# A four-layer graph network on one core: input products made four pairs of row blocks ahead, their sums parked in the next pair's tile

### What is the reference?

```python
deg = jnp.maximum((adj != 0).astype(jnp.float32).sum(-1), 1.0)
h = jnp.maximum(_layernorm(x, axis=-1), 0.0)
# layer 0
A = adj + jnp.eye(N, dtype=adj.dtype)
deg = A.sum(axis=1)
dinv = jnp.where(deg > 0, jax.lax.rsqrt(deg), 0.0)
A = A * dinv[:, None] * dinv[None, :]
R = x[:SIZE_U] @ weightr
D = x[SIZE_U:] @ weightd
h = jnp.concatenate([R, D], axis=0)
x = x + leaky_relu(A @ h + bias, 0.01)
# layers 1 to 3: h = relu(layernorm(x)), then x = x + act((norm(adj) @ h) @ W + b)
```

### Which lines change?

Four things go together. `x` pairs 0 and 1 and the input weights are loaded ahead of the first tile of `adj`, pairs 2 to 4 between the first tiles. ScalarE copies the transposes of pairs 0 and 1 before its first `convert`, those of pairs 2, 3 and 4 after tiles 1, 2 and 3, and from then on those of pair i+3 where it had copied pair i. TensorE makes the input product of pair i+4 where it had made that of pair i+1. VectorE copies each product out of PSUM (`park_y0`, 128x512 f32) into the two tiles of `g` of the next pair, which hold nothing yet, and `weigh` reads it from there; only the last pair is read from PSUM. The degree part of `weigh` is a function of its own. The doubled identity is made by ScalarE in place of GpSimd. The plan of partial sums (`bursts`) is the same list of steps.

```diff
+LEAD = 4
...
-        x_pairs = slots[:, 1:3]
         park_y0 = slots[:, 0].rearrange("p a c -> p (a c)")
         w_in = slots[:, 3:5].rearrange("p w k n -> p (w k n)").bitcast(F16) \
             .rearrange("p (w s k n) -> p w s k n", w=2, s=2, k=KT)
-        hT = slots[:, 5].rearrange("p a c -> p (a c)").bitcast(F16) \
-            .rearrange("p (s k b n) -> p s k b n", s=2, k=KT, b=2)
+        def hT_of(i):
+            first = part(6 * CW, KT * C) if i == 1 else slots[:, 5].rearrange("p a c -> p (a c)")
+            return first.bitcast(F16).rearrange("p (s k b n) -> p s k b n", s=2, k=KT, b=2)
+        def x_pair(i):
+            return slots[:, 0 if i == 2 else 1 + i % 2]
+        def y0_parked_at(i):
+            return g[:, 2 * i + 2:2 * i + 4].rearrange("p j h c -> p (j h c)").bitcast(F32)
...
+        def bank_in(i):
+            return partial_bank if i == 1 else input_bank
...
-            sp.dma_start(x_pairs[:, 0], x_in_pairs[0]).then_inc(x_pair_in[0], 16)
+            for i in range(2):
+                sp.dma_start(x_pair(i), x_in_pairs[i]).then_inc(x_pair_in[i], 16)
+            for i, w in enumerate((wr, wd)):
+                sp.dma_start(w_in_raw[:, i], w.rearrange("(k p) n -> p k n", p=P)).then_inc(w_in_loaded, 16)
             for k in range(2 * T):
                 if k >= STAGES:
                     sp.wait_ge(a8_made, k + 1 - STAGES)
                 sp.dma_start(stage[:, k % STAGES, :],
                              adj[(k // 2) * P:(k // 2 + 1) * P, (k % 2) * (N // 2):(k % 2 + 1) * (N // 2)]) \
                     .then_inc(stage_in[k % STAGES], 16)
-                if k == 0:
-                    for i, w in enumerate((wr, wd)):
-                        sp.dma_start(w_in_raw[:, i], w.rearrange("(k p) n -> p k n", p=P)).then_inc(w_in_loaded, 16)
-                if k == 2:
-                    sp.dma_start(x_pairs[:, 1], x_in_pairs[1]).then_inc(x_pair_in[1], 16)
+                if k == 1:
+                    sp.dma_start(x_pair(2), x_in_pairs[2]).then_inc(x_pair_in[2], 16)
+                if k in (2, 4):
+                    sp.wait_ge(hT_copied, 2)
+                    i = 3 if k == 2 else 4
+                    sp.dma_start(x_pair(i), x_in_pairs[i]).then_inc(x_pair_in[i % 2], 16)
...
-            rsqrt_var(0)
+            pool.wait_ge(power_made, 1)
+            for i in range(3):
+                rsqrt_var(i)
+            pool.wait_ge(ident2_made, 1)
             for j in range(T):
-                if j > 0 and j % 2 == 0 and j // 2 + 1 < T // 2:
-                    rsqrt_var(j // 2 + 1)
+                if j > 2 and j % 2 == 0 and j // 2 + LEAD < T // 2:
+                    rsqrt_var(j // 2 + LEAD)
+                if j == 0:
+                    rsqrt_deg(0)
                 pool.wait_ge(a8_made, 2 * j + 2)
                 q = j % CT
                 at = a8[:, j % H // CT, j // H, j, q * P:(q + 1) * P]
                 pool.tensor_tensor(at, at, ident2[:, :], ALU.subtract, saturate=False).then_inc(diag_added, 1)
-                if j < 2 or j % 2:
+                if j % 2:
                     rsqrt_deg(j)
-                if j == 0:
-                    rsqrt_var(1)
+                if j in (0, 1, 3):
+                    rsqrt_var(3 + (j + 1) // 2)
...
             def transpose_h(i):
                 pe.wait_ge(h_made, i + 1)
+                if i > 1:
+                    pe.wait_ge(y0_parked, 1 if i == 2 else i)
                 for k in range(KT):
                     for b in range(2):
-                        last = nc.tensor.transpose(input_bank[:, (k * 2 + b) * P:(k * 2 + b + 1) * P],
-                                                   x_pairs[:, i % 2, b, k * P:(k + 1) * P], ident[:, :])
+                        last = nc.tensor.transpose(bank_in(i)[:, (k * 2 + b) * P:(k * 2 + b + 1) * P],
+                                                   x_pair(i)[:, b, k * P:(k + 1) * P], ident[:, :])
                 last.then_inc(hT_done, 1)
             def input_product(i):
                 pe.wait_ge(hT_low, i + 1)
+                if i % (T // 4) == 0:
+                    pe.wait_ge(w_in_made, i // (T // 4) + 1)
                 for b in range(2):
                     for k in range(KT):
                         for h, w in ((0, 0), (0, 1), (1, 0)):
-                            last = nc.tensor.matmul(input_bank[:, b * C:(b + 1) * C], hT[:, h, k, b, :],
+                            last = nc.tensor.matmul(bank_in(i)[:, b * C:(b + 1) * C], hT_of(i)[:, h, k, b, :],
                                                     w_in[:, i // (T // 4), w, k, :],
                                                     start=(k == 0 and h + w == 0), stop=(k == KT - 1 and h == 1))
                 last.then_inc(y0_done, 1)
...
             pe.wait_ge(ident_made, 1)
             transpose_h(0)
+            transpose_h(1)
             pe.wait_ge(wmax_part_made, 1)
-            nc.tensor.transpose(partial_bank[0:1, 0:P], wmax_part[:, 0:1], ident[:, :]).then_inc(wmax_turned, 1)
+            nc.tensor.transpose(bank[0][0:1, 0:P], wmax_part[:, 0:1], ident[:, :]).then_inc(wmax_turned, 1)
             pe.wait_ge(power_made, 1)
             pe.wait_ge(wmax_row_made, 1)
             nc.tensor.matmul(wmax_all[:, :], power[0:1, :], maxes_row[0:1, 0:1], start=True, stop=True).then_inc(wmax_made, 1)
-            pe.wait_ge(w_in_made, 1)
             input_product(0)
-            for i in range(T // 2):
-                if i > 0:
-                    pe.wait_ge(g0_made, weighed(2 * i + 1))
-                    if i + 1 < T // 2:
-                        transpose_h(i + 1)
+            input_product(1)
+            pe.wait_ge(g0_made, weighed(0))
+            stream(0)
+            transpose_h(2)
+            input_product(2)
+            pe.wait_ge(g0_made, weighed(1))
+            stream(1)
+            transpose_h(3)
+            partial_burst(1, bursts[1])
+            input_product(3)
+            transpose_h(4)
+            input_product(4)
+            for i in range(1, T // 2):
+                pe.wait_ge(g0_made, weighed(2 * i + 1))
+                if 1 < i < T // 2 - LEAD:
+                    transpose_h(i + LEAD)
                 for b in range(2):
                     j = 2 * i + b
                     if j == T - 1:
                         break
-                    if i == 0:
-                        pe.wait_ge(g0_made, weighed(j))
-                        if b == 1:
-                            transpose_h(1)
                     stream(j)
+                    if j == 2:
+                        transpose_h(1 + LEAD)
                     if j == T - 2:
                         stream(T - 1)
                         pe.wait_ge(maxes_part_made, 2)
                         nc.tensor.transpose(input_bank[0:4, 0:P], maxes_part[:, :], ident[:, :]).then_inc(maxes_turned, 1)
                     partial_burst(j, bursts[j])
-                    if b == (i == 0) and i + 1 < T // 2:
-                        input_product(i + 1)
+                    if b == 0 and i + LEAD < T // 2:
+                        input_product(i + LEAD)
...
             def copy_hT(i):
                 act.wait_ge(hT_done, i + 1)
-                if i > 0:
+                if i > 1:
                     act.wait_ge(y0_done, i)
-                nc.scalar.activation(hT[:, 0].rearrange("p k b n -> p (k b n)"), input_bank[:, :], ACT.Relu) \
+                nc.scalar.activation(hT_of(i)[:, 0].rearrange("p k b n -> p (k b n)"), bank_in(i)[:, :], ACT.Relu) \
                     .then_inc(hT_copied, 1)
-                if i + 2 < T // 2:
-                    act.dma_start(x_pairs[:, i % 2], x_in_pairs[i + 2]).then_inc(x_pair_in[i % 2], 16)
+                if 2 < i < T // 2 - 2:
+                    act.dma_start(x_pair(i + 2), x_in_pairs[i + 2]).then_inc(x_pair_in[i % 2], 16)
             act.wait_ge(tiny_made, 1)
+            act.wait_ge(ident_made, 1)
+            nc.scalar.activation(ident2[:, :], ident[:, :], ACT.Identity, bias=tiny[:, 0:1], scale=2.0, saturate=False) \
+                .then_inc(ident2_made, 1)
+            for i in range(2):
+                copy_hT(i)
             for j in range(T):
                 if j == T - CT:
                     act.wait_ge(partial_copied, last_parked + 1)
                 convert(j, 0)
                 convert(j, 1)
-                if j % 2 == 0:
-                    copy_hT(j // 2)
+                if 1 <= j <= 3:
+                    copy_hT(j + 1)
+                elif j % 2 == 0 and 1 + LEAD <= j // 2 + LEAD - 1 < T // 2:
+                    copy_hT(j // 2 + LEAD - 1)
...
-            def norm_pair(i):
-                tiles = x_pairs[:, i % 2]
-                dve.wait_ge(x_pair_in[i % 2], 16 * (i // 2 + 1))
-                moments(tiles, 2)
-                V.tensor_scalar(radicand[:, 2:4], mv[:, 0:2, 1], LN_EPS, H_SCALE ** -2, ALU.add, ALU.mult) \
+            def var_pair(i):
+                tiles = x_pair(i)
+                if i == 2:
```

(141 more changed lines are left out.)

### What does the profiler show before the change?

One profiled execution on the slowest core, in us unless ns is written; L12 is line 12 of the kernel. 1 busy time (PEld: TensorE's weight loads), 2 busy tenths in 40 slices (PEclk: granted clock), 3 DMA queues, 4 the chain that ended last, 5 costly groups with the idle time before them and its releaser, 6 DMA issues.

```text
span 937.1 us, 11794 instructions
## 1 busy us (share of the span) xinstructions
PE 909.9 (97%) x4614; PEld 454.0 (48%) x4614; DVE 518.9 (55%) x1102; ACT 327.3 (35%) x455; POOL 145.7 (16%) x179
## 2 busy tenths in 40 slices
PE   4899999999999999999999999999999999999997
PEld 2455455445444454545545454554545444554544
DVE  4555444447898966675846346373655652333416
ACT  5777777743553222131312225142333410010101
POOL 2112222133223001020111021222110100000000
PEclk9999999999999999999999999999999999999999
DMA  9999999977775765634452376566565298666431
GB/s 369 388 376 378 380 376 379 389 248 278 288 254 200 299 225 218 252 123 170 154 223 95 128 276 221 180 227 203 181 223 158 58 319 318 181 214 190 161 109 45
DMA packets 83366, 221.48 MB, mean 236 GB/s; under 512 B 21360, under 2 KB 60784, under 8 KB 62832
## 3 DMA queue, kind: packets, MB, share of 16 engines
q1 hardware_dynamic: 73616, 183.52, 55.5%
q0 software_dynamic: 5888, 33.56, 9.3%
q10 hardware_dynamic: 3808, 3.67, 1.2%
HBM read 159.91 MB, written 56.62 MB: 231 GB/s over the span
## 4 chain that ended last, share of the span: by engine, by line
PE 70%; DMA 14%; DVE 7%; ACT 5%; issue 2%; POOL 1%; ACTq 0%; SPq 0%; DVEq 0%
PE bank L890 58%; DMA arena<-in_adj 13%; PE bank L840 7%; PE bank L718 4%; ACT field L954 3%; DMA field<-s_slabs 1%; DVE stats L1125 1%; DVE arena L1308 1%; ACT arena L1004 1%; DVE field L1358 1%; DVE arena L1379 1%; DVE field L1362 1%; DVE arena L1324 1%; POOL root L633 0%; ACT field L1019 0%
## 5 line engine op out<-in xcount | busy, mean ns | idle before, releaser
L890 PE MATMUL bank<-field 128*128 128x512 fp8e4 x2688 | 585.0, 379 | 2.1 <-DMA field<-s_slabs 1.0
L890 PEld LDWEIGHTS bank<-field 128*128 128x128 f16 x2688 | 262.5, 98 | 315.4 <-DMA field<-s_slabs 1.5
L718 PE MATMUL bank<-field 128*128 128x512 fp8e4 x1024 | 231.4, 384 | 1.1 <-DVE field L1172 1.1
L718 PEld LDWEIGHTS bank<-field 128*128 128x128 f16 x1024 | 101.0, 99 | 117.0 <-issue 5.0
L954 ACT ACTIVATE field<-arena,tiny 128x2048 fp8e4<-128x2048 f32 x64 | 128.1, 2001 | 50.8 <-DMA arena<-in_adj 50.7
L1411 DVE TENSOR_TENSOR arena<-bank,arena 128x512 f32<-128x512 f32 x48 | 32.9, 690 | 155.3 <-PE bank L890 108.5
L1058 ACT ACTIVATE arena<-arena,pooled_unit 128x512 f16<-128x512 f32 x47 | 32.6, 718 | 172.0 <-DVE arena L1411 107.8
L1050 ACT COPY arena<-bank 128x512 f32<-128x512 f32 x36 | 20.4, 582 | 186.8 <-PE bank L890 186.8
L1416 DVE SCALAR_TENSOR_TENSOR arena<-arena,pooled_unit 128x512 f16<-128x512 f32 x47 | 34.3, 751 | 65.6 <-ACT arena L1058 65.6
L1004 ACT ACTIVATE arena<-arena,ln_bias,ln_scale 128x256 f32<-128x256 f32 x88 | 45.6, 589 | 69.1 <-DVE ln_bias L1336 69.1
L840 PE MATMUL bank<-slots,arena 128*128 128x256 f16 x576 | 67.0, 273 | 0.7 <-DVE arena L1526 0.7
(11 more groups left out here) (112 smaller groups left out, 553.2 us busy)
## 6 DMA issues: line engine op xcount, KB each, us to landing
arena<-in_adj SPq DMA_DIRECT2D x64, 1024.0 KB, 6.9
field<-s_slabs SPq DMA_DIRECT2D x60, 1024.0 KB, 5.6
s_slabs<-field POOLq DMA_DIRECT2D x24, 1024.0 KB, 4.4
arena<-x_between_layers SPq DMA_DIRECT2D x24, 512.0 KB, 5.2
x_between_layers<-arena SPq DMA_DIRECT2D x22, 512.0 KB, 3.3
s_slabs<-field SPq DMA_DIRECT2D x4, 1024.0 KB, 5.0
raw_blocks<-field SPq DMA_DIRECT2D x4, 1024.0 KB, 9.4
field<-raw_blocks SPq DMA_DIRECT2D x4, 1024.0 KB, 6.5
```

Source lines behind the costliest of these rows:

```text
L718: done = nc.tensor.matmul(bank_[:, :], g[:, j, s, c * P:(c + 1) * P], columns(ch, j), start=(first and s == 0), stop=(last and s == 1))
L890: done = nc.tensor.matmul(bank[BANK_OF[k]][:, :], t_at(layer, b)[:, T_PLACE[k], q, h, :], rhs[:, CHUNKS[layer - 1][b] * CT + q, :], start= ...
```

### What were the times without the change?

| | |
|---|---|
| runs | 936.63, 941.43, 940.26 us; median 940.26 |
| the profiled execution, its own time / its span | 939.1 / 937.1 us |
| PE busy | 909.9 us, 97% of the span |
| DVE, ACT, POOL busy | 518.9 (55%), 327.3 (35%), 145.7 us (16%) |
| loads of `adj` | 64 of 1024 KB, 6.9 us from issue to landing (median) |
| DMA busy in the first 8 of 40 slices (23.4 us each) | 9, 9, 9, 9, 9, 9, 7, 7 tenths |
| `stream` and `partial_burst` matmuls of 0 to 240 us (L718) | 1024, 231.4 us busy, 384 ns mean |
| `input_product` matmuls (L711) | 192, 24.8 us busy, 281 ns mean |
| ScalarE `convert` (L954) | 64 of 2001 ns, 50.8 us idle ahead of them, 50.7 of that ended by the load of `adj` |

### What happened to the run time?

The edit cost 0.58% of the run time.

The kernel after takes 945.68 us, the median of 9 runs (943.3 to 947.71); the kernel before, timed beside it, takes 940.2 us (936.63 to 945.18). The ratio is 1.0058, with a 95% interval of 1.0035 to 1.0081: 5.5 us slower. The profiled execution of after took 943.81 us, with a span of 941.8 us; that is 4.7 us more than the span of before.

A forecast was written before the change was run, and what follows sets the result against it. The prediction took the transfer of adj, up to about 210 us, as the bound. Transfer time lost, +3 us, less TensorE's lag of 1.6 us gave about +1.4 us: 941.5 us, with a range of 935.5 to 948 us.

The forecast's parts named there:

- The load of adj bounds the stage: While adj is read, up to about 210 us: bound by the transfer, DMA busy 0.92 to 1.01, bytes unchanged.
- TensorE only lags by 1.6 us: At the last pair: TensorE arrives at 204.8 us, its scale ends at 203.21 us; the stage gains at most 1.6 us.
- The over 4 us of products moved into TensorE's idle time at the start: Products of pairs 2 to 4, about 1.5 us each, go into TensorE's early idle time of 13.1 and 4.1 us.
- A lost transfer is not won back: During the load of adj: a saturated transfer does not recover the 2 to 4 us expected to be lost.
- The size of the lost transfer: Load of adj with three staging buffers: 2 to 4 us of transfer time lost, entered as +3 us.
- the 0.5% to which the prediction had given most of its chances: Whole kernel: chance 0.58 of a time within 0.5%, 0.20 of faster and 0.22 of slower by more.
- ScalarE's copies of two pairs of transposes: At the start, before ScalarE's first cast: these copies delay that cast from 7.81 us to about 10 us.
- its figure of 10 us for the first cast: ScalarE's first cast of adj: estimated to start at about 10 us instead of 7.81 us.
- the copies of pairs 2 and 3 wait for TensorE: Early in ScalarE: they wait for TensorE's stream of tiles 0 and 1, starting no earlier than about 17.8 us.

### Why was the prediction right on the direction and small on the size?

**The load of adj bounds the stage, and TensorE only lags by 1.6 us: right.** The prediction took the casts of `adj` for the path that sets the end, and allowed the early products to win back no more than TensorE's lag behind the last pair. In the kernel after TensorE waits for the last pair, and the difference of the profiled spans (4.7 us) is the delay of the last cast (6.32 us) less that lag. The lag belongs to the profiled execution of before: with only the copies of the transposes given to VectorE, at the same time in the median, TensorE waited 1.82 us for the last pair instead. In eleven profiled executions of different kernels the end followed the start of the last cast by 737.3 to 739.4 us. The over 4 us of products moved into TensorE's idle time at the start were worth nothing beyond that.

**A lost transfer is not won back: right for this kernel.** The casts of the kernel after stand 3.0 us late at the fourth, 5.9 us at the 16th, 6.3 us at the last. It is no rule: with the copies of the transposes made by VectorE in place of ScalarE, 5.5 us at the 16th cast had come down to 2.4 us at the last, in one profile.

**The size of the lost transfer, put at 3 us (2 to 4): this is the term that was mis-sized.** It measured 6.3 us at the last cast of the profiled execution. The sum, 3 us lost less 1.6 us of lag, gave 941.5 us; the kernel took 945.68 us, 5.5 us more than before, which is inside the range of 935.5 to 948 us and a little over the 0.5% to which the prediction had given most of its chances.

**What delays the casts: in part wrongly put.** The prediction named ScalarE's copies of two pairs of transposes, and its figure of 10 us for the first cast was met (10.29 us). But with these copies taken from ScalarE altogether the first cast still started at 10.09 us, waiting for its data: the two weights and x pair 1, 768 KB in front of it, make the first half tile land that late. The prediction counted the bytes, found them the same, and did not ask in which order they land. It also had the copies of pairs 2 and 3 wait for TensorE to finish the first two tiles. Such waits came, but the copy of pair 2 found its transposes ready; pair 3's waited 1.14 us and pair 5's 1.82 us.

**The main cause: ScalarE's casts of `adj` are held in the first 60 us, and are not caught up while ScalarE also makes the copies of the transposes.** A cast frees one of three staging buffers, and the fourth half tile was issued at 12.40 us where it had been issued at 9.93 us. That the early hold costs the time is shown on the kernel before. Moving the loads of x pair 1 and the weights ahead of `adj`, and nothing else, made it slower by a ratio of 1.0073 (945.67 against 938.64 us). Holding the first cast 3.65 us with the loads in their old order gave 1.0073 again (946.02 us). Without such a hold it lost nothing.

The change holds the casts in a second way too, by ScalarE's waits for early transposes, 3.0 us between 20 and 60 us. With the start put back in order these waits grew to 9.5 us (one of 5.38 us), the fifth cast came 5.41 us late, and the ratio was 1.0056: nothing gained.

With the copies made by VectorE the hold costs less. The kernel after with that edit alone had its 16th cast 5.5 us late, nearly as late as without it (5.9 us), and a ratio of 1.0029 (1.0002 to 1.0056). With the start in order as well the 16th cast was 4.7 us late, later than in the kernel before with its loads reordered (4.2 us), and the ratio was 1.0021; there the edit brought 946.08 down to 941.78 us. In the kernel before, whose casts are not held, the same edit gained nothing (940.04 beside 939.41 us).

**How the loss divides between the late start and the waits is not shown.** Each is there in a kernel that lost 0.56% or more without the other, and they do not add up: the kernel after has both and lost 0.58%.

**The steady part of the change is not the main cause.** With the start in order and the copies made by VectorE, products four pairs ahead and all the parking cost 0.21%, with an interval of -0.01 to 0.42%. One wait of ScalarE for TensorE, of 4.3 us, was left in that kernel.

**What stays open.** A start 2.1 to 2.3 us behind at the fourth cast became 7 us in both one-part kernels, with no further wait of ScalarE for TensorE beyond 0.3 us. The transfers were busy for the same share of the time and moved 3 to 5% less in it from 60 to 100 us. But a kernel that lost only 0.21% moved as little there (355 and 354 GB/s), so this is not what sets the slow kernels apart, and what turns 2 us into 7 us was not found. Nor was it found why held casts catch up where VectorE makes the copies. ScalarE's time per pair alone does not set the pace, as the kernel before took the same with ScalarE's copies given to VectorE and with each of them made twice (940.04 and 939.57 us beside 939.41 us). Part of the figures of a single profile is the scatter of the load itself, which is several microseconds from one execution to the next.

### What carries over to other kernels?

Where a load runs through a few staging buffers, look first at when the first buffers come free, and at what a schedule puts in front of the first large transfer, also when the bytes are the same in sum. Filling idle time of an engine that only keeps step with such a load gained no more here than the engine's lag at its end; read that lag before moving work. An engine that frees the buffers should not carry work that waits for another engine: give that work to one that may wait, and see that the start of the load stays as it was.

### What did the runs show of the hardware?

Three 256 KB loads put ahead moved the landing of the first 1 MB half tile from 6.52 to 10.35 us, by 3.83 us for 0.79 MB. The transfers did not run at 0.79 MB in 3.83 us meanwhile: from 2 us to that landing the core moved 340 GB/s, 2.84 MB in all, where the kernel before moved 351 GB/s and 1.59 MB (GB/s times the time). The half tile and the loads ahead of it are 2.10 of these 2.84 MB, and 1.31 of the 1.59 MB. So loads issued behind the half tile took part of the transfer too, 0.74 MB against 0.28 MB. First before, then with the loads reordered:

```profile
2.00:6.52 4.52, 0.00 (x0) 0.00 (x0) 1.91 (x7) 0.00 (x1) 0.72 (x1) 1.00 0.97 351
```

```profile
2.00:10.35 8.35, 2.01 (x7) 1.29 (x7) 4.31 (x13) 0.00 (x0) 0.72 (x1) 1.00 0.98 340
```

From 20 to 40 us the kernel before moved 396 GB/s on its one core. The Trainium skill, in "DMA: Bandwidth & Descriptors", section "Bandwidth", measured 425 GB/s for one 16 MB load on a single core and gives about 358 GB/s for each of two cores that stream from the same memory at once; the 396 GB/s here lie between the two, nearer to the single core's figure.

ScalarE's table load took 1.28 us in every kernel. Where the first use of ScalarE waits for data, it stands behind that wait (6.52 to 7.81 us before); where a small operation came first it was over long before the data (1.56 to 2.84 us after). The Trainium skill, in "ScalarE: Activation LUTs", section "What ACT_TABLE_LOAD costs", gives about 1283 ns, which agrees, and a drain of about 1380 ns with it at every switch to a different set of tables; at this first load no drain shows, as the next operation started 0.02 us after the load's end:

```profile
1.56 1.28 ACT L1008 ACT_TABLE_LOAD   x1 [1.56 <-POOL ident L574]
2.86 0.40 ACT L1008 ACTIVATE ident<-ident,tiny 128x128 fp8e4<-128x128 f32 x1
```

And the DMA share hides a slower transfer: two stretches with shares of 0.98 and 0.97 moved 368 and 350 GB/s. Read the last column with it.
